# VectorE's loops over the edge groups of two graph layers: one iteration a round, or two

## The diff under test

VectorE's loop over the iterations takes two iterations a round in both layers. Since both counts (41 and 49) are odd, the first iteration is written out ahead of the loop; 20 rounds are left in layer 0 and 24 in layer 1. The place in the index buffer, `(i & 1) * 2 + half`, becomes a constant. The operations, their order and their semaphores are the same, and the other engines' programs aren't touched.

```diff
-                with dve.Fori(0 if layer else RAWI, ITERS) as i:
-                    for half in range(2):
-                        h = 2 * i + half
-                        ovf, start, end = half_flags(dve, layer, h)
-                        with dve.If(ovf > 0):
-                            wide_groups(layer, h)
-                        ticks(dve, start, end, (tick1, tick2)[layer])
-                        for u in range(0, HALF, 2):
-                            bases = pair_ready(layer, h, u)
-                            for n in range(2):
-                                edges_group(layer, h, u + n, bases[n])
-
-                        stage_idx(layer, h + AHEAD, (i & 1) * 2 + half)
+                def half_of(i, odd, half):
+
+                    h = 2 * i + half
+                    ovf, start, end = half_flags(dve, layer, h)
+                    with dve.If(ovf > 0):
+                        wide_groups(layer, h)
+                    ticks(dve, start, end, (tick1, tick2)[layer])
+                    for u in range(0, HALF, 2):
+                        bases = pair_ready(layer, h, u)
+                        for n in range(2):
+                            edges_group(layer, h, u + n, bases[n])
+
+                    stage_idx(layer, h + AHEAD, odd * 2 + half)
+
+                low = 0 if layer else RAWI
+                for half in range(2):
+                    half_of(low, low % 2, half)
+                with dve.Fori(0, (ITERS - low) // 2) as r:
+                    for n in range(1, 3):
+                        for half in range(2):
+                            half_of(2 * r + (low + n), (low + n) % 2, half)
```

## The computation

```python
def _gcn_layer(x, W, b, edge_weight, edge_src, edge_dst):
    support = x @ W
    msgs = support[edge_src] * edge_weight[:, None]
    agg = jax.ops.segment_sum(msgs, edge_dst, num_segments=N_NODES)
    return agg + b

h = elu(_gcn_layer(layernorm(x), W1, b1, edge_weight, src, dst))
h = elu(_gcn_layer(h, W2, b2, edge_weight, src, dst))
x = x + h
xf = layernorm(x)
H = gelu(xf @ fW1 + fb1)
probs = softmax(H @ Wg + bg)
# out[n] = probs[n, e] * (H[n] @ Wd[e] + bd[e]), e = argmax(probs[n])
x = x + out
```

## Baseline

| | |
|---|---|
| median of three runs | 5653.13 us (5652.32 to 5672.47) |
| profiled execution | 5667.86 us, span 5666.1 us |
| TensorE matmul busy | 3568.1 us, 63% |
| VectorE busy | 2117.3 us, 37% |
| GpSimd busy | 3306.5 us, 58% |
| chain that ended last, of the span | PE 34%, issue 20%, VectorE 2% |
| stretch 1500 to 2500 us (layer 0) | PE 528.94, VectorE 286.00, GpSimd 624.76 us busy |
| stretch 3500 to 4500 us (layer 1) | PE 686.27, VectorE 400.98, GpSimd 593.38 us busy |

### One profiled run, no edit

One profiled execution on the slowest core, in us unless ns is written; L12 is line 12 of the kernel. 1 busy time (PEld: TensorE's weight loads), 2 busy tenths in 40 slices (PEclk: granted clock), 3 DMA queues, 4 the chain that ended last, 5 costly groups with the idle time before them and its releaser, 6 DMA issues.

```text
span 5666.1 us, 84530 instructions
## 1 busy us (share of the span) xinstructions
PE 3568.1 (63%) x21403; PEld 3292.6 (58%) x21404; DVE 2117.3 (37%) x7190; ACT 1218.6 (22%) x2040; POOL 3306.5 (58%) x3464
## 2 busy tenths in 40 slices
PE   3554445555555555557676766767667676768988
PEld 3554434445445455446666666666666666667777
DVE  6663223222222222224334333433434333453332
ACT  4541110000000000003222222322222222332111
POOL 5665555666666666655556556565655555514555
PEclk6666666666666666668777777777777777779999
DMA  4543323333333333323333333333333333334444
GB/s 148 164 154 88 90 86 91 94 94 93 95 92 94 96 94 94 93 82 94 106 111 114 109 107 114 111 114 113 115 109 110 112 114 110 114 130 135 151 155 136
DMA packets 248031, 626.81 MB, mean 111 GB/s; under 512 B 66279, under 2 KB 113014, under 8 KB 247358
## 3 DMA queue, kind: packets, MB, share of 16 engines
q0 software_dynamic: 173664, 491.88, 30.1%
q1 hardware_dynamic: 69646, 103.75, 5.0%
q10 hardware_dynamic: 4176, 26.61, 1.3%
HBM read 519.22 MB, written 103.73 MB: 110 GB/s over the span
## 4 chain that ended last, share of the span: by engine, by line
PE 34%; issue 20%; another core or an unknown queue 4%; DVEq 2%; DMA 2%; DVE 2%; POOL 1%; ACT 1%; POOLq 0%; ACTq 0%; SPq 0%
PE pA L1325 14%; PE pB L1366 13%; PE pC L1348 3%; DMA aggT<-pay_scratch,ids 2%; PE pZ L1335 2%; PE pZ L1359 1%; DVE S L921 1%; PE pA L1466 1%; DVEq L921 0%; PE pT L1354 0%; DVEq L1259 0%; PE pT L1376 0%; PE pB L1456 0%; PE pC L1456 0%
## 5 line engine op out<-in xcount | busy, mean ns | idle before, releaser
L1325 PE MATMUL pA<-S,rows 128*128 128x96 f32 x12544 | 1849.9, 312 | 992.8 <-issue 618.5
L1325 PEld LDWEIGHTS pA<-S,rows 128*128 128x128 f32 x12544 | 1795.0, 228 | 1066.8 <-issue 840.1
L546 POOL DMA_INDIRECT rows<-h_scratch,idx x1564 | 1496.6, 957 | 1084.9 <-issue 405.5
L546 POOL DMA_INDIRECT rows<-xn_scratch,idx x1296 | 1240.9, 957 | 751.2 <-issue 365.9
L1366 PE MATMUL pB<-work,w 128*128 128x128 f32 x3232 | 740.3, 379 | 666.7 <-issue 663.5
L1366 PEld LDWEIGHTS pB<-work,w 128*128 128x128 f32 x3232 | 649.9, 283 | 765.6 <-issue 764.7
L921 DVE TENSOR_SCALAR S<-iota_p,tdst,twgt 128x96 f32<-128x96 f32 x3168 | 898.3, 346 | 313.2 <-issue 280.9
L972 DVE TENSOR_TENSOR aggT<-aggT,pA 128x192 f32 x784 | 276.0, 352 | 1267.2 <-remote 728.1
L1021 DVE TENSOR_TENSOR zb<-pZ,brow 128x256 f32<-128x256 f32 x198 | 84.1, 425 | 1175.0 <-issue 754.7
L1466 PE MATMUL pA<-aggT,work 128*128 x1680 | 387.9, 384 | 9.8 <-DVE work L1255 8.4
L1335 PE MATMUL pZ<-wg,stage 128*128 128x256 f32 x784 | 256.3, 458 | 218.5 <-ACT stage L639 121.2
(11 more groups left out here) (190 smaller groups left out, 2622.6 us busy)
## 6 DMA issues: line engine op xcount, KB each, us to landing
pay_scratch<-work SPq DMA_DIRECT2D x98, 512.0 KB
rows<-h_scratch,idx POOLq DMA_INDIRECT x1564
rows<-xn_scratch,idx POOLq DMA_INDIRECT x1296
work<-in_x_dram ACTq DMA_DIRECT2D x15, 896.0 KB
xn_scratch<-work ACTq DMA_DIRECT2D x14, 896.0 KB
h_scratch<-work SPq DMA_DIRECT2D x98, 128.0 KB
pay_scratch<-work SPq DMA_DIRECT2D x98, 128.0 KB
work<-in_x_dram SPq DMA_DIRECT2D x97, 128.0 KB
```

The costliest lines, as they stand in the source:

```text
L546: pool.indirect_dma_start(rows[:, s, t, :], None, source, bass.IndirectOffsetOnAxis(at, 0))\
L1325: last = mm(to[:, k * W:(k + 1) * W], rows[:, slot, t, k * P:(k + 1) * P], Sx[:, t, :], start=(t == 0), stop=(t == T - 1))
```

## On the chip

About level: a run takes 0.28% less time than it did.

The changed kernel takes 5647.69 us (median of 29 runs, 5624.47 to 5672.48) against 5665.9 us of the kernel before (29 runs, 5647.2 to 5700.46); the ratio is 0.9972, 95% interval 0.9961 to 0.9983. That is some 16 us (0.28% of 5666), where 35 were forecast: the kernel is faster, but by less than the 0.5% of the likeliest case. The profiled execution has a span of 5646.1 us, before 5666.1.

The account below looks back on a forecast made before the run. Layer 0 was taken as bound by a ring of TensorE, VectorE and GpSimd, layer 1 by TensorE's chain alone. Savings of 30 us and 5 us, 35 us off 5653, gave about 5618 us, range 5560 to 5665 us.

Parts of the forecast that it names:

- the likeliest case: Whole kernel: faster by over 0.5%, given a chance of 0.52, against 0.36 for within 0.5% and 0.12 for slower.
- a jump back costs VectorE a load of instructions: VectorE's loops, both layers: a jump costs some 2.7 to 4.2 us more than a seam without one.
- the two alternating idle times: VectorE ahead of a tick's first operation: 3.02 and 7.19 us in layer 1, 5.53 and 2.79 us in layer 0.
- half of the saved time, 30 of 60 us, is on the path: Layer 0: twenty jumps saved at 3 us are 60 us, of which half, 30 us, shortens the kernel.
- one wait, 13.68 us in which TensorE stood idle: Layer 0: TensorE idle 13.68 us until VectorE's sum came, read as VectorE's late instructions holding the ring of three engines.
- nearly nothing comes of it in layer 1: Layer 1: TensorE's chain runs alone with some 2 us of slack, so 24 jumps at 4 us bring only 5 us.
- The way to the slower side: Shared DMA engines: TensorE's instruction fetches stall 1 us more in 44 rounds, about 5697 us; slower by over 0.5%: 0.12.

## Looking back

### Why the prediction was wrong

The main cause: the waiting that VectorE saves is real, but nearly all of it lies off the path that sets the end. At the 44 seams between two iterations that lost their jump VectorE was idle 3.4 us less each in layer 1 (7.27 to 3.85 us, 24 seams) and 2.2 us less in layer 0 (7.29 to 5.13 us, 20 seams), some 125 us in all; some 16 us reached the end (ratio 0.9972, 0.9961 to 0.9983). The rest VectorE spends waiting at its next addition for TensorE's product: the idle time ahead of those additions grew by 159 us.

- That a jump back costs VectorE a load of instructions, some 3 us, and that the longer of the two alternating idle times is the one behind the jump: right. The changed kernel loads 118 instruction packets fewer. In layer 0 a tick that nothing else holds starts 5 us behind the last operation with a jump and 1.2 us without, in layer 1 7.2 and 3.6 us.
- That in layer 0 half of the saved time, 30 of 60 us, is on the path: this is the step that failed, and the term that was too large. It was drawn from one wait, 13.68 us in which TensorE stood idle until VectorE's sum came, laid to VectorE being late from the jump. But the tick behind the jump had begun before that wait did. In it VectorE built the S matrices of a group one by one, and 10.7 of the 13.68 us were its issue gaps. Such waits of over 5 us stand behind 10 of the 40 jumps only, a quarter, and the changed kernel has nearly as many of them (12, before 13), 7 behind a tick that came early. A quarter of 60 us would be 15 us, near the 16 us measured for the whole change, but that is an estimate and not shown to be the way: lateness put back cost nothing that the runs can tell. With an operation of 4.1 us added behind each half of layer 0 the 31 earliest ticks came 2.8 us later, which by the forecast's half would cost 43 us, and the kernel took 0.9966 (0.9949 to 0.9984) of the time before, no more than without the operations.
- That nearly nothing comes of it in layer 1, since TensorE's chain runs alone there: this agrees with the runs, as far as they tell. With the change in layer 1 alone the ratio is 0.9997 (0.9962 to 1.0032), and 98 added VectorE operations of 4.1 us, 402 us in all, cost the kernel some 14 us. That layer 0 brings the gain agrees too: with the change there alone the ratio is 0.9936 (0.9900 to 0.9971). How it arises there isn't shown.
- The way to the slower side, that VectorE's straight code would take transfer time from TensorE's instructions, didn't come. TensorE loads its loops once (13 packets in all) and so has nothing to be disturbed. It would have been slower had TensorE's loops been made longer: with two iterations a round there as well, TensorE loads 223 packets of 16 KB in layer 1, stands 6 us at each jump, and the kernel takes 1.0278 of the time before. (The Trainium skill, "Runtime: NRT & Kernel Launch", section "Instruction fetch mechanics", gives TensorE 128 KiB of instruction memory and most engines 32 KiB. The packets agree: TensorE's doubled loop of layer 1, some 150 KB a round, is loaded in each round, that of layer 0, 8 packets in all, once; and VectorE's loop before, 5 to 6 packets of 8 KB a round, was loaded in each.)

The likeliest case should have been within half a per cent, as 16 us of 5666 is. What stays open is where the 16 us come from, and with them the more that fewer jumps bring: with eight iterations a round on VectorE the kernel takes 0.9900 (0.9868 to 0.9932), and 23 us of that lie in layer 1 (2558.0 us against the changed kernel's 2580.8), where TensorE waits for VectorE hardly at all. In the traces of layer 1 a jump of VectorE's goes with some 0.7 to 0.9 us more of TensorE's own issue time. With VectorE made as late as before by an operation of 7.2 us, but without the jumps, that issue time didn't come back (7.7 us a half, 8.0 before), which speaks for the loading and against the lateness. That kernel's time, 1.0011 (0.9968 to 1.0054), tells nothing, since its granted clock was lower (0.7345 against 0.7400). How VectorE's loading would reach TensorE no run shows.

### What to carry to other kernels

A jump saved on an engine brings time only where the engine that sets the pace waits for what the jump makes late; before counting it, look at what the late engine did during such a wait, and whether the jump falls into it at all. Sum these waits over the stage rather than read one long one, and take more than one profile before trusting the sum: here it scattered between 162 and 362 us without regard to the change. Unroll an engine's loop with an eye on its instruction queue in the profile: a loop that is loaded in each round (VectorE's here) gains by being longer, one that is loaded once (TensorE's here) can lose far more by it, from the length on at which it no longer stays.

### What the runs showed of the hardware

- TensorE's instruction queue moved 13 packets of 16 KB (0.21 MB) in all with one iteration a round, and 237 (3.88 MB) with two. Of these, layer 0's doubled loop took 8, loaded once; layer 1's took 223, 9 or some 150 KB in each of 24 rounds, and the layer then took 167 us longer, 7 us a round.
- VectorE's instructions come in packets of 8 KB, 5 a round in layer 0 and 6 in layer 1 (206 and 292 in all). Where the loop's code lies can change that: with only the iteration ahead of layer 1's loop written out it was 5 there, and the tick behind a jump came 6.4 to 6.7 us behind the last operation instead of 7.3.
- TensorE's matmuls of the hidden layer come singly, mostly 1.4 us apart (at times 0.7 or 2.1), for some 11 us of each half in layer 1, with no wait and no instruction packets of its own; the gaps end some 2 us after GpSimd's run of gathers does. They are 725 to 747 us of layer 1 before, with the change and with eight a round. VectorE's S operations in layer 0 come 1.4 us apart in the same way while GpSimd gathers, and TensorE's long waits for VectorE are mostly made of this (87 of 121 us). What makes these gaps wasn't tried.
- With eight iterations a round and a VectorE operation of 7.2 us at every second half, TensorE's mean granted clock was 0.7345, against 0.7400 of the kernel before on the same chip.
